# One block with a selective scan and a mixture of experts: the expert bias moved into row 0 of the weights, softplus computed in PSUM slots, new schedule positions

### What does this kernel compute?

```python
x = x + tanh(g_xattn) * ssm(ctx_1024, layernorm(x))    # x (4, 256, 256), ctx (4, 256, 128)
x = x + tanh(g_ffn) * ffn(layernorm(x))

def ssm(ctx, z):
    xc = causal_conv4(in_proj_w @ ctx); u = silu(xc + conv_b)
    dt_lo, B, C = split(x_proj_w @ u)                  # 8, 16, 16 rows
    delta = softplus(dt_proj_w @ dt_lo + dt_proj_b)    # (256 channels, 256 steps)
    state = state * exp(delta * A) + (delta * u) * B   # scan over the 256 steps, 256 x 16 states
    y = sum_n(state * C) + D * u
    return (y * silu(z)).T

def ffn(x):                                            # 8 experts, the 2 best of each row
    logits = x @ gate_w + gate_b
    sel = the two of relu(x @ expert_w[e] + expert_b[e]) with the largest logits
    return mean(sel)
```

### What does the change do?

The normalized row sums to zero over its 256 features. So feature 0 is minus the sum of the others, and subtracting row 0 of each weight matrix from all its rows leaves the product the same, with row 0 of the weights at zero. The freed feature 0 of `xn` is set to one once and row 0 of the weights is overwritten with the bias: the two matmuls of an expert then give the biased result. The subtraction of the 2 MB of expert weights is an accumulating DMA issued by GpSimd behind step 2; its source is the negated row 0, written to DRAM and read back for every partition. The bias matmuls and VectorE's bias additions with their second pass on ScalarE are gone, and so is the splitting of the bias.

For elements 1 to 3 the exponential of softplus, its correction and delta are written into the two `work` slots in PSUM, which stay taken until ScalarE has copied delta to SBUF in two copies of 128 x 256. The reset of the scan at each element's start is a zero written once to the first column of `da`, in place of a huge first delta. Positions in the schedule are changed; of the 16 units of element 2, ten instead of eight lie ahead of the last bank.

```diff
-    (("dt_lo", -16), ("b_rep", -16), ("c_rep", -15), ("dt0", -14), ("dt1", -15), ("soft", -14), ("delta", -12), ("high", -11), ("rest", -11), ("mid", -9), ("low", -8)),
-    (("dt_lo", -27), ("b_rep", -25), ("c_rep", -23), ("dt0", -22), ("dt1", -22), ("soft", -21), ("delta", -18), ("high", -17), ("rest", -17), ("mid", -12), ("low", -8)),
-    (("dt_lo", -26), ("b_rep", -25), ("c_rep", -24), ("dt0", -23), ("dt1", -22), ("soft", -20), ("delta", -18), ("high", -17), ("rest", -17), ("mid", -12), ("low", -10)),
+    (("dt_lo", -16), ("b_rep", -16), ("c_rep", -15), ("dt0", -15), ("dt1", -15), ("soft", -15), ("delta", -12), ("high", -10), ("rest", -12), ("mid", -8), ("low", -8)),
+    (("dt_lo", -25), ("b_rep", -25), ("c_rep", -15), ("dt0", -22), ("dt1", -21), ("soft", -21), ("delta", -19), ("high", -17), ("rest", -17), ("mid", -15), ("low", -14)),
+    (("dt_lo", -26), ("b_rep", -25), ("c_rep", -15), ("dt0", -22), ("dt1", -22), ("soft", -22), ("delta", -20), ("high", -19), ("rest", -19), ("mid", -17), ("low", -16)),
...
-FINISH = ((("gate", 4), ("yt", 4), ("residual", 6), ("normalize", 8), ("xt", 9), ("logits", 10), ("choose", 13)),
-          (("gate", 4), ("yt", 5), ("residual", 6), ("normalize", 7), ("xt", 8), ("logits", 9), ("choose", 10)),
-          (("gate", 2), ("yt", 4), ("residual", 5), ("normalize", 7), ("xt", 8), ("logits", 9), ("choose", 10)))
-UNITS_FROM = (14, 14, 10, 14)
+FINISH = ((("gate", 4), ("yt", 5), ("residual", 5), ("normalize", 8), ("xt", 9), ("logits", 10), ("choose", 11)),
+          (("gate", 5), ("yt", 5), ("residual", 6), ("normalize", 7), ("xt", 8), ("logits", 9), ("choose", 10)),
+          (("gate", 2), ("yt", 5), ("residual", 5), ("normalize", 7), ("xt", 8), ("logits", 9), ("choose", 10)))
+UNITS_FROM = (15, 14, 9, 14)
...
+SHIFT_STEP = 2
...
-SCHEDULE = schedule()
+def in_slots(at):
+
+    slots = {"yt": NT, "xt": NT, "dt_lo": 1, "b_rep": 1, "c_rep": 1, "dt0": 1, "dt1": 1, "logits": 1, "expert": 1}
+    used = len(FIRST)
+    for tasks in at:
+        for place in range(len(tasks)):
+            if tasks[place][0] == "dt0" and used % WORK:
+                tasks[place:place + 2] = tasks[place + 1], tasks[place]
+            used += slots.get(tasks[place][0], 0)
+    return at
+
+
+SCHEDULE = in_slots(schedule())
...
+        negated = nc.dram_tensor("negated", (1, NE * DI), F32).ap()
...
+        def exp_of(b):
+
+            if b == 0:
+                return sp_exp[:]
+            assert order["dt0", b] % WORK == 0 and abs(order["dt1", b] - order["dt0", b]) == 1
+            return work[:, :, 0:L]
...
+            sp.dma_start(first[:], ew_in[0, 0, :].rearrange("(p j) -> p j", p=P)).then_inc(ld_first, 16)
...
-            def repeat_bias():
-
-                sp.wait_ge(in_ready, H * NB // PAIR)
-                sp.wait_ge(u_done, NB)
-                sp.wait_ge(yz_done, 2)
-                for e in range(NE):
-                    row = eb_in.rearrange("(e q) j -> e (q j)", e=NE)[e:e + 1, :]
-                    sp.dma_start(bias_rows(e), row.broadcast_to([P, DI])).then_inc(ld_bias, 16)
...
-            sp.wait_ge(eb_split, 5)
-            sp.wait_ge(eb_cleared, 1)
-            for part in range(PARTS):
-                sp.dma_start(eb_rows[part:part + 1, :], ebp[:, part, :]).then_inc(eb_moved, 16)
+            sp.wait_ge(first_negated, 1)
+            sp.dma_start(negated.rearrange("o (p j) -> (o p) j", p=P), first[:]).then_inc(negated_out, 16)
...
-                    if task[0] == "gate" and task[1] == NB - 2:
-                        repeat_bias()
+                    if task == ("gate", 0):
+                        sp.wait_ge(ew_shifted, 16)
+                        sp.dma_start(ew[0:1, 0, :], eb_in).then_inc(ld_bias, 16)
...
-            pool.wait_ge(ld_eb, 16)
-            nc.gpsimd.tensor_copy(ebp[:, 0, :], eb[:]).then_inc(eb_split, 1)
-            pool.wait_ge(eb_split, 1)
-            nc.gpsimd.tensor_tensor(eb_rest[:], eb[:], ebp[:, 0, :], ALU.subtract).then_inc(eb_split, 1)
-            pool.wait_ge(eb_split, 2)
-            nc.gpsimd.tensor_copy(ebp[:, 1, :], eb_rest[:]).then_inc(eb_split, 1)
-            pool.wait_ge(eb_split, 3)
-            nc.gpsimd.tensor_tensor(eb[:], eb_rest[:], ebp[:, 1, :], ALU.subtract).then_inc(eb_split, 1)
-            pool.wait_ge(eb_split, 4)
-            nc.gpsimd.tensor_copy(ebp[:, 2, :], eb[:]).then_inc(eb_split, 1)
-            nc.gpsimd.memset(eb_rows[:], 0.0).then_inc(eb_cleared, 1)
+            nc.gpsimd.memset(da[:].rearrange("p r (j l) -> p (r j) l", l=L)[:, :, 0:1], 0.0).then_inc(da_zeroed, 1)
+
+            nc.gpsimd.memset(xn[:, :, 0:1], 1.0).then_inc(xn_ones, 1)
             pool.wait_ge(ld_vec, 16)
-
-
+            nc.gpsimd.tensor_tensor(gate_w[:].rearrange("p k e -> p (k e)"), v("gate_w"), v("gate_w0"),
+                                    ALU.subtract).then_inc(gate_shifted, 1)
+
+            pool.wait_ge(ld_first, 16)
+            nc.gpsimd.tensor_scalar(first[:], first[:], -1.0, None, ALU.mult).then_inc(first_negated, 1)
+
+            def shift_weights():
+
+                pool.wait_ge(ld_ew, 16)
+                pool.wait_ge(negated_out, 16)
+                row = negated.rearrange("o (k c) -> o k c", k=1).broadcast_to([P, 2, NE * DI])
+                nc.gpsimd.dma_start(ew[:], row, accum_op=ALU.add).then_inc(ew_shifted, 16)
...
+                if i == SHIFT_STEP:
+                    shift_weights()
...
+                if m == 0:
+                    act.wait_ge(da_zeroed, 1)
                 for j in range(JB):
                     at = m % (NU * SB) * JB + j
-                    cols = slice(j * L, (j + 1) * L)
+                    cols = slice(j * L + 1, (j + 1) * L)
...
+                if b:
+                    nc.scalar.activation(sp_relu[:, h, :], ps, ACT.Relu, bias=v("dt_b", h))
                 nc.scalar.activation(sp_abs[:, h, :], ps, ACT.Abs, bias=v("dt_b", h)).then_inc(sp_abs_done, 1)
-                nc.scalar.activation(sp_relu[:, h, :], ps, ACT.Relu, bias=v("dt_b", h)).then_inc(
-                    free_of(f"dt{h}", b), 1)
+                if b == 0:
+                    nc.scalar.activation(sp_relu[:, h, :], ps, ACT.Relu, bias=v("dt_b", h)).then_inc(
+                        free_of(f"dt{h}", b), 1)
...
+                e = exp_of(b)[:, hs]
+                nc.scalar.activation(e, sp_abs[:, hs], ACT.Exp, scale=-1.0).then_inc(sp_exped, 1)
                 act.wait_ge(sp_exped, parcels(b, n))
-                nc.scalar.activation(sp_one[:, hs], sp_exp[:, hs], ACT.Identity, bias=1.0).then_inc(sp_oned, 1)
+                nc.scalar.activation(sp_one[:, hs], e, ACT.Identity, bias=1.0).then_inc(sp_oned, 1)
...
+                    for h in range(H):
+                        nc.scalar.activation(vals[:, 0, h, :], exp_of(b)[:, h, :], ACT.Copy).then_inc(
+                            free_of(f"dt{h}", b), 1)
+                    await_read(act, "dt0", b)
+                    await_read(act, "dt1", b)
...
-                    nc.scalar.activation(xn[:, t, :], x1[:, b, t, :], ACT.Identity, scale=rstd2[:, b, t:t + 1],
+                    nc.scalar.activation(xn[:, t, 1:], x1[:, b, t, 1:], ACT.Identity, scale=rstd2[:, b, t:t + 1],
...
-                if biased_by_vector(b, unit):
-                    await_read(act, "expert", b, unit)
-                    relu = relus[:, tile % 2, e * DI:(e + 1) * DI]
-                    nc.scalar.activation(relu, relu, ACT.Relu, scale=mask[:, b, unit // NE, e:e + 1]).then_inc(masked, 1)
-                    return
...
-                link(nc.vector.scalar_tensor_tensor(out=sp_rest[:, hs], in0=sp_one[:, hs], scalar=-1.0,
-                                                    in1=sp_exp[:, hs], op0=ALU.add, op1=ALU.subtract))
+                e = exp_of(b)[:, hs]
+                rest = sp_rest[:, hs] if b == 0 else e
+                link(nc.vector.scalar_tensor_tensor(out=rest, in0=sp_one[:, hs], scalar=-1.0, in1=e, op0=ALU.add,
+                                                    op1=ALU.subtract))
                 dve.wait_ge(sp_lned, parcels(b, n))
-                link(nc.vector.tensor_tensor(sp_rest[:, hs], sp_ln[:, hs], sp_rest[:, hs], ALU.subtract))
+                link(nc.vector.tensor_tensor(rest, sp_ln[:, hs], rest, ALU.subtract))
+                delta = vals[:, 0, hs] if b == 0 else e
+                link(nc.vector.tensor_tensor(delta, sp_relu[:, hs], rest, ALU.add))
                 if b:
 
                     dve.wait_ge(rest_done, parcels(b - 1))
                 if b == 1:
 
                     dve.wait_ge(delta_ready, NU * DIRECT)
-                link(nc.vector.tensor_tensor(vals[:, 0, hs], sp_relu[:, hs], sp_rest[:, hs], ALU.add))
                 dve.wait_ge(u_done, b + 1)
-                link(nc.vector.tensor_tensor(vals[:, 1, hs], vals[:, 0, hs], u[:, b, hs], ALU.mult))
-
-                nc.vector.memset(vals[:, 0, hs, 0:1], RESET).then_inc(vals_done, 1)
```

(90 more changed lines are left out.)

### What did one profiled run look like?

How to read it: one execution, slowest core, us unless ns; L and a number is a source line. 1 busy time by engine, 2 the same in 40 slices (tenths; PEclk the granted TensorE clock), 3 DMA queues, 4 the chain that set the end, 5 groups by cost and what they waited for, 6 DMA issues and landing times.

```text
span 199.9 us, 3015 instructions
## 1 busy us (share of the span) xinstructions
PE 175.3 (88%) x984; PEld 100.6 (50%) x984; DVE 174.8 (87%) x300; ACT 127.2 (64%) x282; POOL 122.4 (61%) x95
## 2 busy tenths in 40 slices
PE   8699996469865889899898999999999999899993
PEld 7269761024220134433465556566565666677761
DVE  0795999999999999969999979988898796699994
ACT  2487669998945445866578486567578473334552
POOL 0051339559964957976799999999999591200000
PEclk9999996559755558965899999999999999999999
DMA  5900334923511021050010417400000000001020
GB/s 190 352 17 3 92 92 134 358 68 105 160 50 52 0 71 37 1 156 0 3 56 0 107 43 183 144 0 0 0 3 2 0 0 5 0 26 50 28 84 26
DMA packets 18368, 13.49 MB, mean 67 GB/s; under 512 B 1864, under 2 KB 17712, under 8 KB 18224
## 3 DMA queue, kind: packets, MB, share of 16 engines
q1 hardware_dynamic: 17024, 12.19, 20.3%
q10 hardware_dynamic: 1328, 1.10, 1.8%
HBM read 9.08 MB, written 4.19 MB: 66 GB/s over the span
## 4 chain that ended last, share of the span: by engine, by line
PE 30%; POOL 20%; DVE 19%; issue 15%; ACT 8%; DMA 6%; POOLq 1%; SPq 1%; DVEq 0%; ACTq 0%
PE work L1154 10%; POOL state L581 9%; DVE state L852 7%; DVE du_ps L843 4%; DMA ctx<-ctxt 3%; PE du_ps L1067 3%; PE y_ps L1111 3%; PE du_ps L1035 3%; ACT da L632 2%; PE delta_ps L1067 2%; PE work L1051 2%; POOL vals_rest L499 2%; ACT gate_z L647 2%; DVE x L969 2%; DVE relus L921 2%
## 5 line engine op out<-in xcount | busy, mean ns | idle before, releaser
L581 POOL TENSOR_TENSOR state<-state,c_rep 128x1024 f32<-128x1024 f32 x31 | 73.3, 2373 | 17.8 <-DVE state L852 17.6
L852 DVE TENSOR_TENSOR_SCAN state<-da,du_ps 128x512 f32<-128x512 f32 x64 | 77.3, 1210 | 0.1
L632 ACT ACTIVATE da<-delta_ps,a_neg 128x256 f32<-128x256 f32 x128 | 53.2, 472 | 18.9 <-PE delta_ps L1067 14.8
L1154 PE MATMUL work<-ew,xnt 128*128 128x256 f32 x256 | 64.8, 385 | 0.4
L843 DVE TENSOR_TENSOR du_ps<-du_ps,b_rep 128x512 f32<-128x512 f32 x64 | 43.6, 682 | 7.2 <-PE du_ps L1067 5.7
L1154 PEld LDWEIGHTS work<-ew,xnt 128*128 128x128 f32 x256 | 44.6, 193 | 9.8 <-DVE relus L921 2.0
L736 ACT ACTIVATE relus<-work,mask 128x256 f32<-128x256 f32 x50 | 23.8, 475 | 31.2 <-PE work L1154 25.4
L1067 PE MATMUL du_ps<-stack,spread 96*128 96x512 bf16 x60 | 27.4, 457 | 11.4 <-DVE state L852 9.5
L1067 PE MATMUL delta_ps<-stack,spread 96*128 96x512 bf16 x60 | 27.5, 459 | 0.0
L1111 PE MATMUL y_ps<-state,gather 128*32 128x256 f32 x256 | 23.6, 451 | 0.0
L1067 PEld LDWEIGHTS du_ps<-stack,spread 96*128 96x128 bf16 x60 | 6.3, 104 | 29.9 <-DVE state L852 17.0
(11 more groups left out here) (104 smaller groups left out, 211.2 us busy)
## 6 DMA issues: line engine op xcount, KB each, us to landing
turn<-parts SPq DMA_DIRECT2D x9, 256.0 KB, 2.6
stack<-turn SPq DMA_DIRECT2D x18, 128.0 KB, 2.9
ew<-ew_in SPq DMA_DIRECT2D x1, 2048.0 KB, 8.0
xs<-x_in ACTq DMA_DIRECT2D x1, 1024.0 KB, 8.4
out<-x SPq DMA_DIRECT2D x8, 128.0 KB, 1.7
turn<-parts SPq DMA_DIRECT2D x6, 128.0 KB, 1.9
stack<-turn SPq DMA_DIRECT2D x12, 64.0 KB, 2.2
ctx<-ctxt SPq DMA_DIRECT2D x2, 256.0 KB, 4.5
```

The source lines that it names most:

```text
L581: nc.gpsimd.tensor_tensor(strips, strips, c_wide, ALU.mult).then_inc(scaled, 1)
L632: ins = nc.scalar.activation(da[:, m % DA_RING, cols], delta_ps[:, m % 2, cols], ACT.Exp, scale=a_neg[:, at:at + 1])
L852: nc.vector.tensor_tensor_scan(state[:, m // NU % RING, cols], da[:, m % DA_RING, :], du_ps[:, m % DU_RING, :], 0.0, ALU.mult, ALU.add).th ...
L1154: ins = nc.tensor.matmul(ps, xnt[:, b, t, k, :], ew[:, k, cols], start=(k == 0 and rows), stop=(k == 1))
```

### What were the times without the change?

| | us |
|---|---|
| median of 3 runs (202.06 to 204.81) | 204.21 |
| the profiled execution | 201.7 |
| its span | 199.9 |
| TensorE / VectorE / ScalarE / GpSimd busy | 175.3 / 174.8 / 127.2 / 122.4 |
| VectorE busy in 35 to 60, 60 to 90, 90 to 120, 120 to 150 | 24.70, 27.88, 28.57, 27.57 |
| GpSimd busy in the same stretches | 18.41, 21.88, 26.73, 28.74 |
| VectorE and TensorE busy in 180 to 200 | 16.51, 16.07 |
| scan, line 852, 64 times | 77.3 |
| product with B, line 843, 64 times | 43.6 |
| idle of VectorE ahead of line 843 for TensorE's spreading (line 1067) | 5.7 |
| bias matmuls, line 1152, 50 times | 13.9 |
| VectorE's bias additions, line 921, 14 times | 6.0 |
| granted clock of TensorE in 35 to 60, 60 to 90, 120 to 150 | 0.64, 0.67, 1.00 |

### What happened to the run time?

New time over old: 1.0132, so slower.

| | before | changed |
|---|---|---|
| median, us | 204.19 | 205.24 |
| the profiled execution's span, us | 199.9 | 203.4 |
| start of the last two scans (one row of the timeline), us | 164.4 | 171.9 |
| from there to the end of the span, us | 35.5 | 31.5 |
| VectorE busy, us | 174.8 | 167.4 |

The ratio is 1.0132, interval 1.0079 to 1.0185: slower by 1.3%. VectorE has 7.4 us less work and 10.9 us more idle time. The tail, counted from the start of the last two scans, is 4.0 us shorter, and the way to them is 7.5 us longer.

The account below looks back on a forecast made before the run. VectorE was taken to bound the banks, TensorE and VectorE by turns the tail. Terms -3.0 - 1.0 - 1.8 - 1.5 + 1.3 = -6.0 gave 198.2 us, range 194.5 to 203.0.

Parts of the forecast that it names:

- at least double: Shift of the expert weights: the accumulating load should take at least double the 8.0 us of the plain 2 MB load.
- the way to the other side: Issuing the 2 MB accumulation holds GpSimd, its packets delay element 1's parts, banks stand still: 208.2 us; slower by over 2%, 0.08.
- the term of 1.3 us: Shift of the weights: accumulating load beside the transfers of element 1's parts, and GpSimd's time to issue it: +1.3 us.
- the long softplus operations on SBUF: VectorE lines 820 and 823: 3.5 us excess read as waiting for GpSimd, most gone with PSUM operands: -3.0 us.
- The added copies of ScalarE: Copies added on ScalarE: claimed off the path, since ScalarE is busy for 64% of the span; no time added.
- the 5.7 us for which VectorE had waited for TensorE: Ahead of the last bank: units without bias matmuls shorten only this wait: -1.0 us.
- cheaper units: Tail behind the last bank: sixteen expert units at 0.87 us, 13.9 against 15.7 us: -1.8 us.
- units moved ahead and the mask: Two units moved ahead of the last bank, cheaper ones before the routing; mask, not TensorE, holds the last element: -1.5 us.

### Why was the prediction wrong?

Forecast were 198.2 us and a gain of 3%; measured was 205.24 us, a loss of 1.3% (interval 0.8 to 1.9%).

**The main cause: the accumulating transfer of 2 MB that shifts the expert weights ran beside the transfers that turn the parts of delta of element 1.** The prediction gave it 1.3 us. Added alone to the kernel before, it cost 4.2 us (ratio 1.0206, interval 1.0174 to 1.0237). In the changed kernel, cutting it to 128 KB (which leaves 120 of the 128 partitions of weights unshifted), or issuing the whole of it behind step 8 instead of step 2, brought the ratio to before from 1.0132 to 0.9964 and 0.9968: 3.3 us. In plain medians it is 205.24 against 201.50 and 201.37, 3.7 to 3.9 us; the kernel before had 204.19 beside the first and 202.15 beside the others. The trace shows the path. The transfer was issued at 43.5 us and took 14.2 us (1.8 times the 7.8 of the plain load, where the prediction had at least double). From 45 to 57 us the DMA engines were busy 94% of the time and more, before 40 to 55%. A write of element 1's parts, which lands within 3.2 us otherwise, took 11.1 us, and TensorE waited 7.0 us for the stack, against 1.8 before. The prediction did say that the two run beside each other, and it named this delay as the way to the other side, at 10 us beyond its sum; the step that failed is the term of 1.3 us, which was set without looking up when the parts are needed. It could have been read from the trace before: element 1's parts went out at 44.7 us and were first used at 56.9 us, with TensorE already waiting 1.8 us for them. There was no slack to spend. The Trainium skill, "DMA: Bandwidth & Descriptors", section "Issuing engines are not separate DMA queues", states that DMAs started by different engines run on the same 16 DMA engines and interleave; the 11.1 us in place of 3.2 agree with the shared engines, since the two transfers were issued by GpSimd and SyncE.

**Softplus in PSUM: the mechanism was right, its worth was not.** The forecast was -3.0 us, from the long softplus operations on SBUF that wait for GpSimd. The first two 128x512 operations went from a mean of 1198 and 1367 ns to 674 and 696, over three elements 3.6 us less work for VectorE. The Trainium skill, "SBUF — State Buffer", section "SBUF: two separate sides", says that a VectorE operation with two SBUF inputs and a GpSimd operation that reads SBUF exclude each other for a whole instruction. The trace agrees: before, an operation of VectorE on two SBUF operands lasted 2.72 us and ended at 38.1, just behind the end of GpSimd's multiplications at 37.6; after, with a PSUM operand, one took 0.68 us in the midst of them. But with the 2 MB out of the way behind step 8, softplus put back into SBUF gave a ratio of 1.0006 and softplus in PSUM 0.9968: 0.8 us, with intervals that overlap. The step that failed is that a saving on the engine that sets the pace reaches the end. VectorE came to its next bank 1.0 us earlier (39.2 for 40.2 us) and then waited 2.05 us for the exponential. ScalarE was in the gates of z between two table loads until 43.85 us, and had begun with them 1.0 us later than before (36.2 for 35.2 us), so one half of that wait is VectorE's earliness and the other ScalarE's delay. Behind that VectorE waited 2.17 us for TensorE. The added copies of ScalarE were put off the path because ScalarE is busy for 64% of the span; but from 35 to 45 us it worked 9.94 of 10 us, the copies could start only at 45.3, and TensorE waited 0.48 us for the slots that they free.

**Ahead of the last bank no gain of the freed bias matmuls is to be seen.** The forecast was -1.0 us, from the 5.7 us for which VectorE had waited for TensorE. These waits rose to 12.5 us. With the transfer late and eight of element 2's units in the banks, as before, they were still 6.9 us, with all 40 bias matmuls gone from the banks. What those matmuls are worth by themselves was not measured. One of the waits, the 2.17 us at 50 us, lies behind two FP32 projections of element 2 that the new positions put into the same bank. The eight matmuls took 3.81 us at a granted clock of 0.50; with softplus in SBUF and the late transfer, at the same positions, the clock was 0.94 there, the eight took 2.27 us and the wait was 1.01 us. So some 1.0 us of it is left at nearly full clock and 1.2 go with the clock; that the first part comes from the positions is argued, as they were put back in no run. A second piece is in VectorE's routing of element 2: the cast of the indices, line 910, took 1.28 us instead of 0.40 (1.27 to 1.28 in the variants of the changed kernel) and ended with an addition of GpSimd that ran beside it, from 162.0 to 163.3 us: a collision like the ones that softplus had. What else of the new positions costs time in the banks was not taken apart.

**The tail came out near its forecast, by luck in part, and what was moved out of it was paid ahead of it.** The forecast was -3.3 us (-1.8 for cheaper units, where 16 units at 0.975 us are 15.6 and not 15.7, and -1.5 for units moved ahead and the mask) and the tail is 4.0 us shorter (35.5 to 31.5). Without bias matmuls and without VectorE's additions the units follow each other every 0.87 us (VectorE adds them onto x from 198.17, 199.03 and 199.90 us on). But of these 4.0 us, 1.7 are the two units moved ahead of the last bank, and there they cost 2.3 us: with them back in the tail the time was 201.12 us, against 201.37, both with the late transfer. TensorE limits the last banks as well, so it was the same work on the same engine. The prediction counted the gain and not the price. Nor did the mask come to hold the last element: ScalarE waited 0.75 us for it once, and TensorE ran its last 17 units in one stretch of 15.30 us.

In sum: -6.0 was forecast; the two profiled executions give -4.0 in the tail and +7.5 ahead of it, 3.5 us more, and the medians 1.05 us more. Of the 7.5 us, 2.9 are gone when the transfer is cut to 128 KB (the last two scans then start at 169.05 and not 171.91 us), and a further 3.0 with the two units back in the tail (166.04); 1.7 us are left beyond the 164.4 of before, in spite of VectorE's 3.6 us less work on softplus. Without the collision the ratio is 0.997, and with the two units back in the tail 0.993 (0.9885 to 0.9964).

### What carries over to other kernels?

A large background transfer is priced by what runs beside it: look up in the trace which small transfers lie in its window, and how long somebody already waits for them. The same 2 MB cost 3.3 us behind step 2 and nothing measurable behind step 8, with an equally late small transfer in both. Work saved on the engine that sets the pace counts only up to the next thing that this engine would have reached too early, so follow the timeline one or two banks beyond the saving. A gap behind a stretch of matmuls has two parents, how many they are and the clock that they were granted, so compare both before blaming the schedule. And moving work off the tail is a gain only if its engine has idle time where the work goes.

### What did the runs show of the hardware?

A DMA that accumulates 2 MB onto SBUF from one row in DRAM, read for every partition, took 13.7 to 15.2 us, where the plain load took 7.7 to 8.2: less than double in each run. A write of 256 KB issued beside it landed after 10.9 to 12.5 us, and in four of the six kernels reads of 128 KB after 10.0 to 11.7, in place of some 3. GpSimd itself was taken for only 1.4 us by its issue, and for 1.08 by that of 128 KB.
